# Scatters shared between two program blocks, a token-major output projection, normalisations applied by ScalarE, and key 0 by one-row contractions

## The diff under test

- `project_out` starts the first 20 of the 64 scatters of a layer; the other 44 are issued by GpSimd at the start of the block `experts`. GpSimd's constants, and in layer 0 the bias rows and the extra table columns, are made in `project_out`.
- The output projection takes the attention output as weights and the output weights as the moving operand, in 128-column pieces, and so gives token-major rows; ScalarE's copy and the eight transposes behind it are gone. Its PSUM and `y` are doubled.
- VectorE only measures mean and variance; GpSimd makes a factor and a shift, and ScalarE applies them. In `combine` ScalarE also weighs the first of the two rows, and VectorE adds the residual in an instruction of its own.
- In layer 0's attention the mask is added only in the 128 columns that lie on the edge of the window; for queries from 256 on the values of key 0 are contracted over one row.

```diff
                     keys = K[buf][:, j, r, 0:P]
                     if r == 0:
-                        pe.matmul(dst, keys, Q[buf][:, j, 4 * half:4 * half + 4, 0:P],
-                                  start=True, stop=False, skip_group_check=True)
-                        c = P if half == 0 else 0
-                        last = pe.matmul(dst[:, c:], M["identB"][:], M["row0"][:, half * HALF + c:(half + 1) * HALF],
-                                         start=False, stop=True, skip_group_check=True)
+                        last = pe.matmul(dst, keys, Q[buf][:, j, 4 * half:4 * half + 4, 0:P],
+                                         start=True, stop=half == 1, skip_group_check=True)
+                        if half == 0:
+                            last = pe.matmul(dst[:, P:2 * P], M["identB"][:], M["row0"][:, P:2 * P],
+                                             start=False, stop=True, skip_group_check=True)
...
+                near = max(lo, min(hi, window(r)[1]))
                 for j in range(G):
-                    if r == 0:
-                        weights = wide[:, j, lo * P:hi * P]
-                    else:
+                    rows = o[32 * j:32 * j + HD + 1]
+                    if r == 0 and near > lo:
+                        last = pe.matmul(rows[:, lo * P:near * P], value(u, r, j), wide[:, j, lo * P:near * P],
+                                         start=True, stop=False, skip_group_check=True)
+                    elif r:
                         a = lo - window(r)[0]
-                        weights = prob[:, slot(r), j, a:a + hi - lo, 0:P]
-                    last = pe.matmul(o[32 * j:32 * j + HD + 1, lo * P:hi * P], value(u, r, j), weights,
-                                     start=r == 0, stop=False, skip_group_check=True)
+                        last = pe.matmul(rows[:, lo * P:hi * P], value(u, r, j), prob[:, slot(r), j, a:a + hi - lo, 0:P],
+                                         start=False, stop=False, skip_group_check=True)
+                for j in range(G if r == 0 else 0):
+                    last = pe.matmul(o[32 * j:32 * j + HD + 1, near * P:hi * P], value(u, r, j)[0:1],
+                                     wide[0:1, j, near * P:hi * P], start=near == lo, stop=False,
+                                     skip_group_check=True)
                 if r < 2 and (lo, hi) == runs(r)[-1]:
                     last.then_inc(prob_free, 1)
...
+def scatter(pool, M, D, b, k, tiles):
+
+    for t in tiles:
+        n = b * NT + t
+        pool.indirect_dma_start(
+            out=M["slots"], out_offset=bass.IndirectOffsetOnAxis(ap=D["slot"][:, k, n:n + 1], axis=0),
+            in_=token_rows(M, b, k)[:, t, :], in_offset=None).then_inc(D["scattered"], 16)
+
+
+def make_factors(pool, chain, rstd, shift, mv, tmp, minus_half, tiles, ready):
+
+    chain.mark(pool.tensor_scalar(tmp[:, 0:tiles], mv[:, 0:tiles, 1], LN_EPS, None, ALU.add))
+    chain.mark(pool.tensor_scalar(shift[:, 0:tiles], mv[:, 0:tiles, 0], -1.0, None, ALU.mult))
+    chain.settle()
+    chain.do(pool.tensor_tensor(rstd[:, 0:tiles], tmp[:, 0:tiles], minus_half[:, 0:tiles], ALU.pow))
+    pool.tensor_tensor(shift[:, 0:tiles], shift[:, 0:tiles], rstd[:, 0:tiles], ALU.mult).then_inc(ready, 1)
 
...
+            if layer == 0:
+                sp.wait_ge(cleared, 1)
+                for t in range(B * NT // 2):
+                    sp.dma_start(D["b2p"][E * t:E * t + E, t, :], A["L0_ffn_b2"]).then_inc(D["b2_in"], 16)
...
             def project(b):
-                pe.wait_ge(a_kept, b)
-                for c in halves:
+                if b >= 2:
+                    pe.wait_ge(y_made, b - 1)
+                for t in range(NT):
                     for g in range(UPB):
-                        last = pe.matmul(pp[:, c], wop[:, g, :], M["OT"][:, b * UPB + g, c],
-                                         start=g == 0, stop=g == UPB - 1)
+                        last = pe.matmul(pp[b % 2][:, t * P:(t + 1) * P], M["OT"][:, b * UPB + g, t * P:(t + 1) * P],
+                                         wop[:, g, :], start=g == 0, stop=g == UPB - 1)
                 last.then_inc(projected, 1)
-
-            def flip_a(b):
-                pe.wait_ge(a_kept, b + 1)
-                pe.wait_ge(y_made, b)
-                for t in range(NT):
-                    last = pe.transpose(pt[:, t * P:(t + 1) * P], aT[:, t * P:(t + 1) * P], M["identF"][:])
-                last.then_inc(flipped, 1)
 
...
             project(0)
-            flip_a(0)
-            for b in range(1, B):
+            project(1)
+            judge(0)
+            score(0)
+            for b in range(2, B):
                 project(b)
-                if b >= 2:
-                    order(b - 2)
                 judge(b - 1)
-                flip_a(b)
                 score(b - 1)
-            order(B - 2)
+                order(b - 2)
...
+            def apply_x(b):
+                act.wait_ge(factored, max(1, 2 * b))
+                for t in range(NT):
+                    last = act.activation(M["X"][:, b, t, :], y[b % 2][:, t, :], ACT.Identity,
+                                          scale=rstd[0][:, t:t + 1], bias=shift[0][:, t:t + 1])
+                last.then_inc(x_ready, 1)
+
+            def apply_h(b):
+                act.wait_ge(factored, b + 1 if layer else min(2 * b + 3, 2 * B))
+                for t in range(NT):
+                    if layer:
+                        last = act.activation(rows(b, 0)[:, t, 0:P], y[b % 2][:, t, :], ACT.Copy,
+                                              scale=rstd[0][:, t:t + 1])
+                    else:
+                        last = act.activation(rows(b, 0)[:, t, 0:P], M["X"][:, b, t, :], ACT.Identity,
+                                              scale=rstd[1][:, t:t + 1], bias=shift[1][:, t:t + 1])
+                last.then_inc(h_ready, 1)
+
...
+                apply_x(0)
+                for b in range(1, B):
+                    apply_x(b)
+                    keep_v(b - 1)
+                    apply_h(b - 1)
+                    copy(b - 1)
+                keep_v(B - 1)
+                apply_h(B - 1)
+                copy(B - 1)
 
...
+            def measure(src, k, used, b, count):
+                for t in range(NT):
+                    last = dve.bn_stats(stats[:, t, :], src[:, t, :])
+                ch.do(last)
+                if b:
+                    dve.wait_ge(used, b)
+                for t in range(NT):
+                    last = dve.bn_aggr(mv[k][:, t, :], stats[:, t, :])
+                last.then_inc(measured, 1)
+                dve.wait_ge(measured, count)
+
+            def measure_x(b):
+                add(b)
+                measure(y[b % 2], 0, x_ready, b, max(1, 2 * b))
+
+            def measure_h(b):
+                dve.wait_ge(x_ready, b + 1)
+                measure(M["X"][:, b], 1, h_ready, b, min(2 * b + 3, 2 * B))
+
...
+                measure_x(0)
+                for b in range(1, B):
+                    measure_x(b)
+                    measure_h(b - 1)
+                    if b >= 2:
+                        place(b - 2)
+                    choose(b - 1)
+                measure_h(B - 1)
...
+                for b in range(3):
+                    factors_rms(b)
+                    number(b)
+                begin(0, 0)
+                scatter(pool, M, D, 0, 0, range(NT))
+                factors_rms(B - 1)
+                number(B - 1)
+                begin(0, 1)
+                scatter(pool, M, D, 0, 1, range(NT))
+            else:
+                factors_x(0)
+                factors_x(1)
+                factors_h(0)
+                number(0)
+                factors_x(2)
+                factors_h(1)
+                number(1)
+                extra_columns()
+                begin(0, 0)
+                scatter(pool, M, D, 0, 0, range(NT))
+                factors_x(3)
+                factors_h(2)
+                number(2)
+                begin(0, 1)
+                scatter(pool, M, D, 0, 1, range(NT - 1))
+                factors_h(3)
+                number(3)
+                scatter(pool, M, D, 0, 1, range(NT - 1, NT))
+            begin(1, 0)
+            scatter(pool, M, D, 1, 0, range(NT // 2))
 
 
 def experts(nc, A, M, name, layer, W, D, out):
...
+            ready = Chain(pool, chain_p)
+            scatter(pool, M, D, 1, 0, range(NT // 2, NT))
+            scatter(pool, M, D, 1, 1, range(NT))
+            for b in range(2, B):
+                for k in range(2):
+                    scatter(pool, M, D, b, k, range(NT))
...
+            def weigh_first(b):
+                act.wait_ge(back_in[b], 32)
+                if b >= 2:
+                    act.wait_ge(measured, b - 1)
+                for n in range(NT):
+                    last = act.activation(part0[b % 2][:, n, :], back[:, 0, b, n, :], ACT.Copy,
+                                          scale=gate[:, 0, b * NT + n:b * NT + n + 1])
```

(213 more changed lines are left out.)

67 lines of the change are left out of this document (28 added, 39 removed).

## The program it belongs to

```python
# layer 0 attention: window of 128 either way, key 0 and query 0 are global
attend = dist <= WINDOW
attend = attend | glb[:, None] | glb[None, :]
weights = softmax(where(attend, q @ k.T * SCALE, -inf))
x = layernorm(x + (weights @ v) @ Wo.T)
# layer 0 experts
w, idx = top_k(x @ router_W + router_b, 2); w = softmax(w)
h = layernorm(x) * ln_g + ln_b
y = gelu(h @ W1[e] + b1[e]) @ W2[e] + b2[e] + x
x = layernorm(x + sum_over_chosen(w * y))
# layer 1: a scan with a norm, then
h = rmsnorm(x) ; x = x + full_attention(h) @ wo
h2 = rmsnorm(x)
shared = swiglu(h2, sh_gate, sh_up, sh_down)
spec = sum_over_chosen(w * (silu(h2 @ e_gate[e]) * (h2 @ e_up[e]) @ e_down[e]))
x = layernorm(x0 + x + shared + spec)
```

## Baseline

| | us |
|---|---|
| median of 3 runs (lowest, highest) | 2271.99 (2271.14, 2272.45) |
| the profiled execution, its own time | 2271.66 |
| the profiled execution, its span in the trace | 2269.9 |

### One profiled run, no edit

How to read it: one execution, slowest core, us unless ns; L and a number is a source line. 1 busy time by engine, 2 the same in 40 slices (tenths; PEclk the granted TensorE clock), 3 DMA queues, 4 the chain that set the end, 5 groups by cost and what they waited for, 6 DMA issues and landing times. The chain is left out here.

```text
span 2269.9 us, 32420 instructions
## 1 busy us (share of the span) xinstructions
PE 1746.3 (77%) x10376; PEld 756.4 (33%) x10392; DVE 1451.4 (64%) x3363; ACT 1038.0 (46%) x1762; POOL 637.7 (28%) x743
## 2 busy tenths in 40 slices
PE   5899999985306992546899999999999986418990
PEld 3233333322305991323122222222222213306880
DVE  5877777744505336687988888888888813514556
ACT  3255665561102551103377777777777771101330
POOL 5133333342572552334000000000000001650662
PEclk8699999997657995767699999999999998659995
DMA  4354444402011223004111112111111002110224
GB/s 133 101 96 106 108 103 108 98 15 80 25 50 37 73 66 84 0 0 125 51 23 26 28 26 43 29 26 26 27 33 39 4 7 66 34 41 16 85 78 117
DMA packets 135326, 126.55 MB, mean 56 GB/s; under 512 B 28192, under 2 KB 117840, under 8 KB 130576
## 3 DMA queue, kind: packets, MB, share of 16 engines
q1 hardware_dynamic: 126096, 106.02, 19.6%
q0 software_dynamic: 9088, 18.70, 2.3%
HBM read 71.71 MB, written 50.84 MB: 54 GB/s over the span
## 5 line engine op out<-in xcount | busy, mean ns | idle before, releaser
L675 DVE TENSOR_REDUCE att_negmax<-att_one 128x1 f32<-128x1024 f32 x512 | 603.0, 1219 | 124.5 <-PE att_one L502 124.4
L502 PE MATMUL att_st<-in_q,in_k 96*128 96x512 bf16 x1024 | 391.6, 385 | 13.5 <-ACT att_prob L630 4.9
L502 PE MATMUL att_one<-in_k,in_q 96*128 96x512 bf16 x1024 | 360.1, 397 | 22.9 <-DVE att_negmax L675 14.3
L630 ACT ACTIVATE HT<-att_st 128x512 f32<-128x512 f32 x512 | 279.5, 597 | 151.2 <-PE att_st L502 151.0
L630 ACT ACTIVATE att_prob<-att_st 128x512 f32<-128x512 f32 x512 | 277.6, 596 | 92.2 <-PE att_st L502 92.1
L718 POOL TENSOR_TENSOR OT<-OT,att_recip 128x1024 f32 x16 | 37.6, 2353 | 788.6 <-DMA att_recip<-rsum 788.6
L1015 DVE CUSTOM_DVE_ANT_0 att_junk<-att_one,band 128x387 bf16<-128x387 f32 (+1 forms) x448 | 227.1, 539 | 46.2 <-PE att_one L838 44.9
L502 PEld LDWEIGHTS att_st<-in_q,in_k 96*128 96x128 bf16 x1024 | 97.4, 96 | 428.7 <-ACT att_prob L630 190.5
L968 ACT ACTIVATE att_prob<-att_st 128x774 f32<-128x774 f32 (+1 forms) x224 | 175.0, 787 | 116.0 <-PE att_st L863 115.5
L1573 POOL DMA_INDIRECT sent<-moe_ys,moe_target x156 | 158.4, 1015 | 200.2 <-ACT moe_ys L1691 172.3
L838 PE MATMUL att_one<-in_k,in_q 96*128 96x387 bf16 (+1 forms) x448 | 152.2, 341 | 20.9 <-DVE att_tops L1015 18.3
(11 more groups left out here) (298 smaller groups left out, 2263.1 us busy)
## 6 DMA issues: line engine op xcount, KB each, us to landing
slots<-blank SPq DMA_DIRECT2D x64, 258.0 KB, 4.8
moe_xs<-slots SPq DMA_DIRECT2D x78, 129.0 KB, 2.2
in_q<-parts SPq DMA_DIRECT2D x48, 193.5 KB
in_k<-parts SPq DMA_DIRECT2D x48, 193.5 KB
in_q<-parts SPq DMA_DIRECT2D x48, 192.0 KB
in_k<-parts SPq DMA_DIRECT2D x48, 192.0 KB
OT<-sent SPq DMA_DIRECT2D x16, 512.0 KB, 7.1
parts<-OT SPq DMA_DIRECT2D x24, 258.0 KB, 6.5
```

Source lines behind the costliest of these rows:

```text
L502: last = pe.matmul(dst[:, c:c + n], left[:, j, r * P:(r + 1) * P], right[:, j, t0:t0 + n], start=True, stop=not masks, skip_group_check=True)
L630: act.activation(prob[r % 2][:, j, c0:c0 + n], st[:, step % 2, 0:n], ACT.Exp, scale=SCALE).then_inc(prob_ready, 1)
L675: dve.tensor_reduce(negmax[buf][:, k:k + 1], one[k % 2][:, 0:width(r)], AX.X, ALU.max, negate=True).then_inc(one_free, 1)
```

## A guess before measuring

The prediction took GpSimd to set the end around the experts, and TensorE to be about 93% busy in layer 0's attention. Its terms 25 + 43 + 8 + 6 + 15 = 97 us gave 2175 us, range 2153 to 2199.

## On the chip

The edit saved 3.6% of the run time.

| | before | after |
|---|---|---|
| median, us | 2272.22 | 2189.63 |
| lowest, highest, us | 2271.14, 2279.14 | 2187.97, 2197.06 |
| profiled span, us | 2269.9 | 2186.2 |

The ratio after to before is 0.9637, 95% interval 0.9607 to 0.9666: 82 us less (76 to 89). The forecast was 2175 us, with 2153 to 2199 as the range.

The account below looks back on a forecast made before the run.

Parts of the forecast that it names:

- 25 + 43 us: Around the scatters, 44 of them beside other work: 25 us gained in layer 0, 43 us in layer 1.
- The parts that it named for layer 0: Most of 28 us goes, about 5 us stay; scatters start some 6 us earlier, GpSimd waits about 5 us: 25 us gained.
- Attention: Layer 0's attention: three quarters to five sixths of mask columns go, some given back; 1 us a unit, 15 in all.
- That VectorE would take back a part: Layer 0's attention: four more pairs of value matmuls and waits for VectorE give some of the mask gain back.
- The scatters start some 6 us earlier: Layer 0: some 6 us earlier, since VectorE no longer applies norms; in layer 1 the scatters start no earlier.
- GpSimd waits about 7 us for the last placement: Layer 1: GpSimd reaches the meeting early and waits about 7 us there for the last placement.
- The term of 43 us: Layer 1: the shared expert's 53 us are covered, GpSimd waits about 7 us, scatters start no earlier: 43 us.
- Combine: 8 us gained in layer 0, 6 in layer 1, where the single output buffer makes each apply wait for a store.
- the 6.2 assumed: Combine: VectorE's 9.8 us a sequence fall to about 6.2 without applying and half the weighing.
- The strong case for slower: 128-column projections and ScalarE's place in routing delay the first scatter by 50 us a layer: about 2280 us; slower 0.03.
- the forecast's 97: Sum of the gains over the kernel: 25 + 43 + 8 + 6 + 15 = 97 us, so 2175 us.

## Review

### Why the prediction was right, and why it was 15 us too low

**The main cause: 44 of a layer's 64 scatters now run beside work that used to wait for them.** GpSimd issues one scatter in 1.26 us, and this chain of 81 us a layer had the tables, gates and gated bias of layer 0 (28 us behind the meeting of the engines) and the shared expert of layer 1 (53 us) after it. With the sharing alone undone the kernel took 2252.3 instead of 2189.6 us; by the ratios to the kernel before, 0.9918 and 0.9637, the sharing is 64 of the 82 us. The traces show 22.7 us of it ahead of layer 0's first expert matmul and 38.8 ahead of layer 1's. The forecast took the change's work around the scatters for 25 + 43 us and got 20.1 + 38.0. The parts that it named for layer 0 add up to 24 and not to 25.

**Attention: right, with two details off.** The forecast was 15 us, because TensorE bounds that stage and most mask columns go. The stage ended 17.5 us earlier, and with the attention edits alone the kernel took 14 us less (10 to 18). In five traces with this attention code the stage ended at 512.0 to 515.3 us, so the 2.5 us over the forecast are no more than the spread. Of the mask columns six sevenths go (a head had 384 + 512, and has 128), where the forecast took three quarters to five sixths. The masks carry the gain: their time in 320 us fell from 29.4 to 11.5 us. The one-row contraction saves no time by itself: 8 instructions with 512 columns took 1.04 us with one row as with 128, and their weight loads of 9 columns took 84 and 89 ns. Its use is that with key 0 alone contracted no mask is needed for these queries. The Trainium skill, in TensorE: Matmul & The Clock Gate, section LDWEIGHTS (loading the stationary operand), says that a weight load's time goes with its columns and not with the contraction rows; the trace agrees to 5 ns. That VectorE would take back a part was wrong: TensorE's waits for its maxima were 22.1 us in 320 before and 22.9 after.

**"The scatters start some 6 us earlier" in layer 0, and no later in layer 1: the step that failed.** These are the first scatters of both layers, before the change and then after it; the output projection had started at 529.5 and 1892.4, and at 512.0 and 1852.2:

```profile
587.82 1.24 POOL L1441 DMA_INDIRECT slots<-OT,dis_slot  x1 [2.72 <-DVE dis_slot L1394]
...
1941.83 1.11 POOL L1441 DMA_INDIRECT slots<-OT,dis_slot  x1 [3.67 <-DVE dis_slot L1394]
```

```profile
568.75 1.23 POOL L1189 DMA_INDIRECT slots<-OT,dis_slot  x1 [7.05 <-DVE dis_slot L1476]
...
1906.31 1.11 POOL L1189 DMA_INDIRECT slots<-OT,dis_slot  x1 [9.44 <-DVE dis_slot L1476]
```

From the projection's start the first scatter came after 56.7 us in layer 0 (58.3 before) and after 54.1 us in layer 1 (49.4 before): 4 to 5 us missed in each. VectorE was freed of the norms as forecast, but then waited for the other engines. From one sequence's scores to the next one's, over the first three sequences, 23.4 and 24.1 us passed in layer 0 (before 23.8 and 21.6) and 21.5 and 23.2 in layer 1 (before 17.5 and 19.2). Four things lie in this chain:

- ScalarE's eight applies of 128 columns took 3.18 us a sequence in layer 0, and GpSimd's factor and shift 2.6 us ahead of them. Before, VectorE applied each half of a sequence in 1.12 us, behind a factor that GpSimd made in 1.3 us.
- The projection in 128-column pieces took 8.8 to 9.5 us a sequence, against 7.1 in 512-column pieces. With ScalarE's copy (1.02) and the transposes (1.1 to 1.9) gone, it gave back what they had saved, as the forecast had said for layer 1.
- TensorE waited up to 9.6 us for ScalarE ahead of each set of scores and then ran at the lower of its two clocks (granted clock 0.50), 3.58 us where 1.95 is possible. Busied with idle matmuls in these waits it reached the first expert matmul 3.4 us earlier in layer 0 and 6.4 in layer 1, and the kernel measured 2183.1 us. The granted clock from the projection's start to the first scatter was 0.88 in layer 0 before and 0.74 after. The Trainium skill, in TensorE: Matmul & The Clock Gate, Part 1, says that the chip gates this clock by how busy TensorE has been of late; both readings agree.
- TensorE's instructions stand in a new order. The ranks of a sequence's rows in their experts, without which nothing can be placed, were computed ahead of the next sequence's scores and are now behind them. Before, in layer 0, the ranks followed the choices of experts at once; now, here in layer 1, they come 16.3 us after them (19.5 in layer 0), and VectorE stands still for 10.10 us:

```profile
568.91 0.31 DVE L1377 TENSOR_TENSOR_SCAN dis_before<-dis_resets,dis_taken 128x72 f32<-128x72 f32 x1
569.33 0.66 PE L1263 MATMUL out_pr<-dis_taken,dis_earlier 128*128 128x64 f32 x2 [10.60 <-issue]
```

```profile
1887.01 0.31 DVE L1459 TENSOR_TENSOR_SCAN dis_before<-dis_resets,dis_taken 128x72 f32<-128x72 f32 x1
1903.64 0.67 PE L1298 MATMUL out_pr<-dis_taken,dis_earlier 128*128 128x64 f32 x2
1904.78 0.23 DVE L1468 TENSOR_TENSOR out_rank<-out_pr,dis_region 128x64 f32<-128x64 f32 x1 [10.10 <-PE out_pr L1299]
```

An estimate from VectorE's waits for the ranks (9.13 us in layer 0, 10.10 in layer 1): in the old order the first scatter could have come some 9 us sooner. What that would save in all was not tried: GpSimd's later scatters wait for the last sequence's factors, and in layer 1 for the last placement, and these hang on the pace of the whole chain. Of the four only the clock was tried by a run.

**"GpSimd waits about 7 us for the last placement" in layer 1: 13.9 us.** Its 20 scatters ended long before the slower routing. The meeting itself no longer stands behind the last scatter, which had cost 5.6 us, so the way from the first scatter to the end of the scatters and the meeting grew by 6.3 us (92.5 to 98.8), about the 7 forecast. The term of 43 us was short by the late start. More scatters ahead of the meeting did not help: with 32 instead of 20 the pause fell to 3.6 us and no change of the time could be seen (2188.9 us), as the meeting came 4.9 us later and the shared expert then ended last.

**Combine: right in kind, 3 us too good.** Forecast were 8 and 6 us, measured 6.0 and 5.0, by the traces alone; no run tried it by itself. A sequence took VectorE 5.8 us where nothing held it, under the 6.2 assumed, but 9.3 us passed from the second to the third, because ScalarE weighs the third behind the apply of the first. In layer 1 the single output buffer did make applies wait, 0.97 us for the second and 3.30 for the fourth; these two came 6.5 us after the one before, where the forecast had about 7.

**Nobody had counted 3.4 us that came back in untouched code.** Layer 1's scan and attention took 980.7 us against 977.3. These are stretches of TensorE's work at the start of that attention, before the change and then after it, at the same distance from GpSimd's first instruction there; the columns are the stretch, its length, busy time, granted clock, share of DMA and GB/s:

```profile
1106.75:1113.75 7.00, 6.04 (x15) 0.52 0.02 4
1113.75:1120.75 7.00, 6.38 (x31) 1.00 0.00 0
```

```profile
1064.43:1071.43 7.00, 6.05 (x15) 0.50 0.02 4
1071.43:1078.43 7.00, 7.00 (x21) 0.50 0.00 0
1078.43:1085.43 7.00, 6.33 (x33) 0.92 0.00 0
```

After the change the second stretch still runs at the lower clock (0.50 for 1.00), and holds 21 matmuls for 31. From GpSimd's first instruction of the attention to its first division it takes 144.3 and 144.6 us in the two traced kernels that have the old output projection and experts, and 146.9 to 147.2 in the four that have the new ones: 2.5 us. Another 1.3 us lie ahead of that instruction, and 0.4 came back behind. Why the rise of the clock moves with the code ahead of it was not tried.

**The strong case for slower** was that projection and ScalarE's place in the routing chain delay the first scatter by 50 us a layer. The mechanism is real and its size was a tenth: 4 to 5 us against the forecast. (Twice 50 us on 2175 make 2275 and not 2280.)

The sum: of the 13 us by which the forecast's 97 exceeded the 83.7 between the traces, 5 lie in layer 0's routing and 5 in layer 1's, 3 in combine and 3.4 in layer 1's scan and attention, and 2.5 came back as attention gained more than forecast; the rest is in half microseconds.

### What to carry to other kernels

When one engine's serial chain ends ahead of a meeting of all engines, move part of that chain behind the meeting, beside work that does not need its result: that one edit gave 64 of 82 us. Then look for the next branch before moving more, as the two may be nearly as long. Handing norms from VectorE to ScalarE did not shorten this routing chain, which goes round all engines once a sequence: VectorE then waited instead, and TensorE, waiting longer, came back at its lower clock. And when instructions of one engine are put in a new order, look for what now stands behind a wait that it does not need.

### What the runs showed of the hardware that was not expected

- When TensorE's granted clock rises can differ for identical code: the start of layer 1's attention ran 2.5 us longer in all four kernels with the new blocks ahead of it. In the two traces compared the rise to full clock came some 8 us later, worked out from the shares of full clock in the stretches of 7 us above (0.52, and 0.92).
- Scores behind added matmuls did not always run at full speed: 2.69 and 3.01 us in layer 0, 1.95 in layer 1, with waits of 1.60 and 2.48 us ahead of the slow ones and 2.47 ahead of a fast one.
- From GpSimd's last scatter ahead of a meeting of the engines to its first instruction behind it 5.56 us passed in layer 0 before the change and 3.09 after, though a scatter had just been issued in both. After the change VectorE came to that meeting 1.2 us later than GpSimd. With 32 scatters ahead of the meeting in layer 1 GpSimd came last, and it was 3.61 us. What makes the difference was not tried.
